# Cross-attention loop: the broadcast of the softmax reciprocals and the output projection moved behind the attention product, with the broadcast in the score banks

## The chip, the cores and the metric

The kernel runs on one core of a Trainium2 chip. The metric is the device time of one execution in microseconds. Engines are named as in the profile: PE is TensorE (PEld its weight loads), DVE is VectorE, ACT is ScalarE, POOL is GpSimd, SP is SyncE, which issues most DMAs.

## The reference

The function is a cross-attention layer with a residual, then a mixture-of-experts layer with a residual. Cut to what matters:

```python
# x: (4, 256, 128) queries, ctx: (4, 256, 128), 16 heads of 64
xn, ln = layer_norm(ctx, g_x, b_x), layer_norm(layernorm(x), g_l, b_l)
q = split_heads(ln @ Wq) * 64 ** -0.5
k, v = split_heads(concat([xn, ln]) @ Wkv)        # 512 keys
attn = softmax(where(mask, q @ k.T, -max), axis=-1)
out = layer_norm(merge_heads(attn @ v) @ Wout, g_o, b_o)
x = x + out
# then 64 experts (top 8 by affinity) and a shared expert, silu, hidden width 64
x = x + ffn(layernorm(x))
```

## The kernel before

Everything is in fp32 accuracy; an operand that would lose too much is split into a high and a low part (fp32r, or fp16 for the probabilities and v), and each product is three matmuls: high by high, high by low, low by high.

**Stages.** An opening computes v for all keys, then comes the attention loop, then the output's layer norm and the router, then the experts (32 tiles of two experts, `up`, `down`, `spread(f)`, `weigh`). The change touches the attention loop alone.

**The attention loop.** `STEPS` is 32: 8 pairs of heads times 4 batches. One step is one pair of heads in one batch: 256 queries by 512 keys for two heads, that is `TILES` = 4 score tiles of 128 queries by 512 keys. Tile t is query half t // 2, head t % 2. For step i:
- `keys(i)`, `queries(j)` on PE (lines 711 to 713) make K, and Q for two steps at a time, so `queries` runs in every other iteration. ACT takes them out as `k_hi`, `q_hi`, DVE makes `k_lo` (`k_low`, L1192) and `q_lo` (`q_low`, L1197).
- `scores(i, 0)` makes tiles 0 and 1, `scores(i, 1)` tiles 2 and 3 (L767), six matmuls each, the two heads in the two halves of the array's rows. DVE's `mask_scores(i, t)` (L1162, in the profile CUSTOM_DVE_ANT_0, with its `neg_max`) adds the mask, writes `sc` and takes the row's extreme. ACT turns it into `prob` with `exp(i, t)` (L540).
- Tiles 0 to 2 are split into fp16 by POOL (`split`, L407 and L409) and transposed by a DMA that SP issues (L329, semaphores `s_turned`). Tile 3 is transposed by PE (`turn_last`, L836) and taken out by ACT (L556) and DVE (`last_low`, L1185).
- `attend(i)` (L811) is probabilities by v, 24 matmuls into the first half of AV_BANK.
- `invert(i)` (DVE, L1171) takes the reciprocals of the row sums. `spread_inverse(i)` (PE, L825, four matmuls of 64 output rows, eight records in the profile) broadcasts them over the partitions, and `normalise_out(i)` (DVE) copies that to `rinv_sb` (L1176) and multiplies `attend`'s output by it into `ao` (L1180). `project(i)` (PE, L848) multiplies `ao` by Wout and accumulates in OUT_BANK.

**The order** on each engine is the order of the code; an engine waits at an instruction until its semaphores have come. PE's loop at pass i holds scores of step i, `turn_last` of i-1, `attend` and `spread_inverse` of i-2, `project` of i-3 and `keys` of i+2. PE has 8 PSUM banks: the score tiles rotate through three of them (2, 3, 4), so a `scores` waits until DVE has masked the tile that held the bank (`s_masked`):

```python
            def scores(i, qt):

                at = i % 2 * S + qt * P
                taken = i * TILES + 2 * qt + 2 - SCORE_BANKS
                if taken > 0:
                    pe.wait_ge(s_masked, taken)
```

After the loop, `turn_out` (L860) transposes the projected output, DVE takes the moments (L1073), and `normalise_out` and `project` of step 31 follow.

## Time and profile before

| | us |
|---|---|
| time before, median of 3 runs (405.96 to 408.53) | 408.36 |
| profiled execution | 408.53 |
| its span | 406.7 |
| PE busy | 352.8 (87%) |
| DVE busy | 304.1 (75%) |
| ACT busy | 269.5 (66%) |
| POOL busy | 260.3 (64%) |
| mean granted PE clock | 0.954 of full |

The shares are averages over stages with different limits, so the attention loop has to be read from windows and from the timeline. In the timeline a row has the start in us, the time in us, engine, line, operation, what it writes and reads with shapes, how many merged, and in brackets how long the engine had been idle and what ended that. For PE and PEld the numbers behind the names ("64\*128") are the rows and columns of the array that the group uses. "issue" means that the engine waited for nothing that the profile shows.

### The profile page before, as it was taken

The numbers are of one execution on the slowest core, as the hardware profiler recorded it, in microseconds if no ns is written. First come the engines' busy times: TensorE is split into PE (matmuls) and PEld (weight loads), VectorE is DVE, ScalarE is ACT, GpSimd is POOL, SyncE is SP. The second block draws the span as 40 slices with busy tenths as digits, with TensorE's granted clock in tenths as the row PEclk, the third lists the DMA queues.
The fourth block names the chain that finished last, engine by engine and source line by source line (L and its number), as shares of the span: only waits on it lengthen the run. The fifth ranks groups of instructions, "written<-read, shape, count | busy, mean of one in ns | idle before, by whom it ended". The sixth has DMA issues, their size and how long they took to land.

```text
span 406.7 us, 7794 instructions
## 1 busy us (share of the span) xinstructions
PE 352.8 (87%) x2369; PEld 242.2 (60%) x2369; DVE 304.1 (75%) x712; ACT 269.5 (66%) x547; POOL 260.3 (64%) x348
## 2 busy tenths in 40 slices
PE   0269796999999999999999999732899999999996
PEld 0247363666666666666666666421666777777774
DVE  2889676878878778777778778428578777778895
ACT  3469686778777787786768877504586666666681
POOL 4224312878889698888587988903126777766692
PEclk9999879999999999999999999965589999999999
DMA  8300030898998989789898799930000000000001
GB/s 247 76 0 1 18 61 0 143 166 122 176 142 134 151 144 172 135 123 178 176 162 144 119 192 133 169 40 1 1 2 0 0 0 0 0 0 0 2 0 53
DMA packets 121123, 34.40 MB, mean 85 GB/s; under 512 B 110976, under 2 KB 120704, under 8 KB 121088
## 3 DMA queue, kind: packets, MB, share of 16 engines
q1 hardware_dynamic: 120656, 32.39, 46.7%
q10 hardware_dynamic: 432, 1.57, 1.2%
q8 instruction: 18, 0.29, 0.3%
q14 instruction: 17, 0.14, 0.1%
HBM read 8.26 MB, written 0.52 MB: 22 GB/s over the span
## 4 chain that ended last, share of the span: by engine, by line
PE 51%; DMA 14%; POOL 12%; DVE 11%; issue 6%; ACT 5%; SPq 0%; DVEq 0%; POOLq 0%; ACTq 0%
DMA pT<-p 12%; PE ps L711 10%; PE ps L712 9%; PE ps L713 9%; POOL p L409 7%; PE ps L767 6%; PE ps L811 5%; POOL p L407 5%; PE ps L952 4%; DVE v L1205 3%; DMA tok<-in_ctx 2%; PE ps L848 2%; PE ps L836 2%; PE ps L825 2%; ACT v L572 2%
## 5 line engine op out<-in xcount | busy, mean ns | idle before, releaser
L409 POOL TENSOR_TENSOR p<-prob,p 128x512 f16<-128x512 f32 x96 | 111.7, 1164 | 7.7
L1162 DVE CUSTOM_DVE_ANT_0 sc<-ps,mask_add 128x512 f32<-128x512 f32 x128 | 83.3, 689 | 34.3 <-PE ps L767 32.8
L540 ACT ACTIVATE prob<-sc,p_bias 128x512 f32<-128x512 f32 x128 | 91.6, 717 | 8.4 <-POOL p L409 6.7
L407 POOL CAST p<-prob 128x512 f16<-128x512 f32 x96 | 58.6, 611 | 51.9 <-ACT prob L540 29.2
L1355 DVE TENSOR_TENSOR h<-h,ps 128x1024 f32<-128x1024 f32 (+1 forms) x32 | 39.1, 1221 | 18.9 <-PE ps L952 17.6
L811 PE MATMUL ps<-pT,v 128*64 128x256 f16 x768 | 49.3, 279 | 4.1 <-DMA pT<-p 4.0
L811 PEld LDWEIGHTS ps<-pT,v 128*64 128x64 f16 x768 | 40.5, 111 | 9.7 <-issue 8.8
L548 ACT ACTIVATE p_bias<-neg_max,ln_range 128x2 f32<-128x2 f32 x64 | 18.5, 290 | 41.5 <-DVE neg_max L1162 41.4
L665 ACT ACTIVATE h<-ps 128x1024 f32 (+1 forms) x32 | 32.8, 1027 | 17.6 <-PE ps L713 17.6
L434 POOL CAST wu_hi<-wup_s 128x128 fp32r (+1 forms) x30 | 25.9, 864 | 25.2 <-PE ps L713 24.9
L672 ACT ACTIVATE h_hi<-h 128x1024 fp32r (+1 forms) x26 | 27.6, 1061 | 13.1 <-PE ps L713 12.1
L767 PE MATMUL ps<-k_hi,q_hi 64*128 64x512 f32 x128 | 31.9, 494 | 2.3 <-DVE neg_max L1162 1.3
L1359 DVE TENSOR_TENSOR h_lo<-h,h_hi 128x1024 fp32r<-128x1024 f32 x26 | 31.8, 1224 | 0.0
L848 PE MATMUL ps<-ao,wo_s 128*128 128x256 f32 x64 | 22.8, 438 | 8.3 <-DVE ao L1180 8.2
L711 PE MATMUL ps<-xf_hi,wu_hi 128*128 128x512 f32 x60 | 28.8, 480 | 0.0
L1205 DVE SCALAR_TENSOR_TENSOR v<-ps,range_v,v 128x512 f16<-128x512 f32 x32 | 23.0, 748 | 6.9 <-ACT v L572 6.6
L1185 DVE TENSOR_TENSOR pT<-ps,pT 128x512 f16<-128x512 f32 x32 | 21.7, 679 | 8.4 <-ACT pT L556 8.3
L767 PE MATMUL ps<-k_lo,q_hi 64*128 64x512 f32 x128 | 25.4, 392 | 0.0
L767 PE MATMUL ps<-k_hi,q_lo 64*128 64x512 f32 x128 | 25.3, 391 | 0.0
L572 ACT ACTIVATE v<-ps,range_v 128x512 f16<-128x512 f32 x32 | 21.2, 691 | 5.9 <-PE ps L713 2.8
L712 PE MATMUL ps<-xf_lo,wu_hi 128*128 128x512 f32 x60 | 24.0, 400 | 0.0
L713 PE MATMUL ps<-xf_hi,wu_lo 128*128 128x512 f32 x60 | 23.9, 399 | 0.0
(198 smaller groups left out, 787.1 us busy)
## 6 DMA issues: line engine op xcount, KB each, us to landing
wup_s<-in_L_ffn_W_up SPq DMA_DIRECT2D x8, 256.0 KB, 3.8
wdn_s<-in_L_ffn_W_down SPq DMA_DIRECT2D x8, 256.0 KB, 4.0
pT<-p SPq DMA_TRANSPOSE x96, 3.3
wkv_s<-in_L_xattn_Wkv ACTq DMA_DIRECT2D x2, 512.0 KB, 6.1
x_in<-in_x SPq DMA_DIRECT2D x2, 256.0 KB, 7.4
tok<-in_ctx SPq DMA_DIRECT2D x4, 128.0 KB, 8.1
wq_s<-in_L_xattn_Wq ACTq DMA_DIRECT2D x1, 512.0 KB, 8.4
wo_s<-in_L_xattn_Wout SPq DMA_DIRECT2D x1, 512.0 KB, 5.3
```

Of the source, the lines that this page charges most:

```text
L407: pool.tensor_copy(p16[:, t, 0, :], prob[:, t, :]).then_inc(s_phi, 1)
L409: pool.tensor_tensor(p16[:, t, 1, :], prob[:, t, :], p16[:, t, 0, :], ALU.subtract).then_inc(s_plo, 1)
L540: act.activation(prob[:, t, :], sc[:, t, :], ACT.Exp, bias=p_bias[:, t:t + 1], scale=-1.0, accum_out=p_sum[:, i % 2, t:t + 1]).then_inc(s_ ...
L665: act.activation(h_all[:, bass.ds(f * T, T)].rearrange("p (a c) -> p a c", a=2), ps[:, U_BANK + 2 * u:U_BANK + 2 * u + 2, :], ACT.Silu).th ...
L711: pe.matmul(o, a_hi, b_hi, start=start, stop=False, skip_group_check=skip)
L712: pe.matmul(o, a_hi, b_lo, start=False, stop=False, skip_group_check=skip)
L713: return pe.matmul(o, a_lo, b_hi, start=False, stop=stop, skip_group_check=skip)
L767: mm = pe.matmul(ps[:, score_bank(i, 2 * qt + head), :], a[rows, i // 2 % 2, at:at + P], c[rows, i % 2, :], start=(n == 0), stop=(n == 2), ...
L811: mm = pe.matmul(ps[cut, AV_BANK, 0:S], v16[:, b * KT + j, v, pair * P + head * DH:pair * P + (head + 1) * DH], pT[:, i % 2, head, p * KT ...
L1162: return dve.tensor_tensor_reduce(sc[:, t, :], ps[:, score_bank(i, t), :], mask_add[:, step(i)[2], :], -SCALE, -LEAST, ALU.add, ALU.min, n ...
L1205: dve.scalar_tensor_tensor(out=v16[:, here[1], 1, here[2]], in0=ps[:, v_bank(n), :], scalar=range_v[:, 6:7], in1=v16[:, here[1], 0, here[2 ...
L1355: dve.tensor_tensor(hv, hv, ps[:, CW_BANK:CW_BANK + 2, :], ALU.mult).then_inc(s_h, 1)
```

## The change

The broadcast of the reciprocals no longer writes into AV_BANK but takes a turn in the rotation of the three score banks: the list `turns` holds, for each pass, the four score tiles and then the broadcast of step i-2, and `turn_before` gives whoever had the bank before, three turns earlier. On PE `spread_inverse(i-2)` and `project(i-3)` move from between the two `scores` to behind `attend(i-2)`; `attend` now waits itself until the `ao` of the step before is made. On DVE the copy to `rinv_sb` is a function of its own, `take_inverse`, behind the fourth mask, and the product into `ao` (`normalise_out`) moves to the head of the next round.

```diff
--- before.py
+++ after.py
@@ -179,8 +179,18 @@
 
             return i // (STEPS // 2), i % (STEPS // 2) // 2, 2 * (i // (STEPS // 2)) + i % 2
 
-        def score_bank(i, t):
-            return SCORE_BANK + (i * TILES + t) % SCORE_BANKS
+        turns = [(what, i, t) for i in range(STEPS + 2)
+                 for what, t in [("score", t) for t in range(TILES) if i < STEPS] + [("spread", 0)]
+                 if what == "score" or i >= 2]
+        turns = [(what, i - 2 if what == "spread" else i, t) for what, i, t in turns]
+
+        def turn_bank(*what):
+            return SCORE_BANK + turns.index(what) % SCORE_BANKS
+
+        def turn_before(*what):
+
+            n = turns.index(what) - SCORE_BANKS
+            return turns[n] if n >= 0 else None
 
         def v_bank(n):
 
@@ -758,16 +768,25 @@
             def scores(i, qt):
 
                 at = i % 2 * S + qt * P
-                taken = i * TILES + 2 * qt + 2 - SCORE_BANKS
-                if taken > 0:
-                    pe.wait_ge(s_masked, taken)
+                for head in range(2):
+                    follow(turn_before("score", i, 2 * qt + head))
                 for n, (a, c) in enumerate(((q_hi, k_hi), (q_hi, k_lo), (q_lo, k_hi))):
                     for head in range(2):
                         rows = slice(head * DH, (head + 1) * DH)
-                        mm = pe.matmul(ps[:, score_bank(i, 2 * qt + head), :], a[rows, i // 2 % 2, at:at + P],
+                        mm = pe.matmul(ps[:, turn_bank("score", i, 2 * qt + head), :], a[rows, i // 2 % 2, at:at + P],
                                        c[rows, i % 2, :], start=(n == 0), stop=(n == 2), skip_group_check=True)
                         if n == 2:
                             mm.then_inc(s_score, 1)
+
+            def follow(earlier):
+
+                if earlier is None:
+                    return
+                what, i, t = earlier
+                if what == "score":
+                    pe.wait_ge(s_masked, i * TILES + t + 1)
+                else:
+                    pe.wait_ge(s_rbsb, i + 1)
 
             pe.wait_ge(s_squares, 2)
             pe.matmul(ps[:, OUT_BANK, 0:2], ones[:, :], range_v[:, 0:2], start=True, stop=True).then_inc(s_range, 1)
@@ -804,6 +823,8 @@
                 for t in range(DMA_TILES):
                     pe.wait_ge(s_turned[t], 16 * (i + 1))
                 pe.wait_ge(s_lastTlo, i + 1)
+                if i:
+                    pe.wait_ge(s_ao, i)
                 terms = [(j, v, p) for v, p in ((0, 0), (0, 1), (1, 0)) for j in range(KT)]
                 for n, (j, v, p) in enumerate(terms):
                     for head in range(2):
@@ -817,12 +838,11 @@
             def spread_inverse(i):
 
                 pe.wait_ge(s_rinv, i + 1)
-                if i:
-                    pe.wait_ge(s_ao, i)
+                follow(turn_before("spread", i, 0))
                 for qt in range(QT):
                     for head in range(2):
                         t = qt * 2 + head
-                        mm = pe.matmul(ps[head * DH:(head + 1) * DH, AV_BANK, S + qt * P:S + (qt + 1) * P],
+                        mm = pe.matmul(ps[head * DH:(head + 1) * DH, turn_bank("spread", i, 0), qt * P:(qt + 1) * P],
                                        p_rinv[:, i % 2, t:t + 1].broadcast_to([P, DH]), ident[:, :],
                                        start=True, stop=True)
                 mm.then_inc(s_rb, 1)
@@ -871,16 +891,14 @@
                     pe.wait_ge(s_klo, i + 1)
                     pe.wait_ge(s_qlo, i // 2 + 1)
                     scores(i, 0)
-                if i >= 3:
-                    project(i - 3)
-                if i >= 2:
-                    spread_inverse(i - 2)
-                if i < STEPS:
                     scores(i, 1)
                 if i <= STEPS:
                     turn_last(i - 1)
                 if i >= 2:
                     attend(i - 2)
+                    spread_inverse(i - 2)
+                if i >= 3:
+                    project(i - 3)
                 if i + 2 < STEPS:
                     keys(i + 2)
                     if i % 2 == 0:
@@ -1159,7 +1177,7 @@
                 if i:
                     dve.wait_ge(s_exp, (i - 1) * TILES + t + 1)
                 dve.sem_inc(s_held, 1)
-                return dve.tensor_tensor_reduce(sc[:, t, :], ps[:, score_bank(i, t), :],
+                return dve.tensor_tensor_reduce(sc[:, t, :], ps[:, turn_bank("score", i, t), :],
                                                 mask_add[:, step(i)[2], :], -SCALE, -LEAST, ALU.add, ALU.min,
                                                 neg_max[:, t:t + 1]).then_inc(s_masked, 1)
 
@@ -1170,10 +1188,16 @@
                     dve.wait_ge(s_rb, i - 1)
                 dve.reciprocal(p_rinv[:, i % 2, :], p_sum[:, i % 2, :]).then_inc(s_rinv, 1)
 
+            def take_inverse(i):
+
+                dve.wait_ge(s_rb, i + 1)
+                if i:
+                    dve.wait_ge(s_ao, i)
+                dve.tensor_copy(rinv_sb[:, :], ps[:, turn_bank("spread", i, 0), 0:S]).then_inc(s_rbsb, 1)
+
             def normalise_out(i):
 
                 dve.wait_ge(s_av, i + 1)
-                dve.tensor_copy(rinv_sb[:, :], ps[:, AV_BANK, S:2 * S]).then_inc(s_rbsb, 1)
                 dve.wait_ge(s_rbsb, i + 1)
                 if i:
                     dve.wait_ge(s_wout, i)
@@ -1265,21 +1289,26 @@
                 ins.then_inc(s_xh, 1)
 
             for i in range(1, STEPS):
+                if i >= 3:
+                    normalise_out(i - 3)
                 mask_scores(i, 0)
                 mask_scores(i, 1)
                 if i + 1 < STEPS:
                     k_low(i + 1)
                 mask_scores(i, 2)
                 mask_scores(i, 3)
+                if i >= 2:
+                    take_inverse(i - 2)
                 if i + 1 < STEPS and i % 2 == 1:
                     q_low((i + 1) // 2)
                 invert(i - 1)
                 last_low(i - 1)
-                if i >= 2:
-                    normalise_out(i - 2)
+            normalise_out(STEPS - 3)
+            take_inverse(STEPS - 2)
             invert(STEPS - 1)
             last_low(STEPS - 1)
             normalise_out(STEPS - 2)
+            take_inverse(STEPS - 1)
             variances(0)
             inverse_std(4, (s_std2, 1), 0)
             centre_and_gain(0)
```

The order that results on PE, in a pass without `queries`, before. The names are read as output, then inputs: `k_hi,q_hi` are scores, `ao,wo_s` is `project`, `ident,p_rinv` is `spread_inverse`, `ident,prob` is `turn_last`, `pT,v` is `attend`, `kv_hi,wk_hi` is `keys`.

```order
L767 MATMUL ps<-k_hi,q_hi 128x512 x2
L767 MATMUL ps<-k_lo,q_hi 128x512 x2
L767 MATMUL ps<-k_hi,q_lo 128x512 x2
L848 MATMUL ps<-ao,wo_s 128x256
L825 MATMUL ps<-ident,p_rinv 64x128 x4
L767 MATMUL ps<-k_hi,q_hi 128x512 x2
L767 MATMUL ps<-k_lo,q_hi 128x512 x2
L767 MATMUL ps<-k_hi,q_lo 128x512 x2
L836 MATMUL ps<-ident,prob 128x128 x4
L811 MATMUL ps<-pT,v_76 64x256 x24
L711 MATMUL ps<-kv_hi,wk_hi 128x512
```

And in the changed kernel:

```order
L776 MATMUL ps<-k_hi,q_hi 128x512 x2
L776 MATMUL ps<-k_lo,q_hi 128x512 x2
L776 MATMUL ps<-k_hi,q_lo 128x512 x2
L776 MATMUL ps<-k_hi,q_hi 128x512 x2
L776 MATMUL ps<-k_lo,q_hi 128x512 x2
L776 MATMUL ps<-k_hi,q_lo 128x512 x2
L856 MATMUL ps<-ident,prob 128x128 x4
L832 MATMUL ps<-pT,v_76 64x256 x24
L845 MATMUL ps<-ident,p_rinv 64x128 x4
L868 MATMUL ps<-ao,wo_s 128x256
L721 MATMUL ps<-kv_hi,wk_hi 128x512
```

The six rows of scores now stand together, and `spread_inverse` and `project` stand between `attend` and `keys`.

DVE in a round with `q_low`, before, from the third mask to the first mask of the next round, with the semaphores that each waits for (`sc,neg_max` is a mask, `p_rinv` is `invert`, `pT<-ps,pT` is `last_low`):

```order
L1162 ISA sc,neg_max<-ps,mask_add 128x512 [waits s_score,s_exp]
L1162 ISA neg_max 128x1
L1162 ISA sc,neg_max<-ps,mask_add 128x512 [waits s_score,s_exp]
L1162 ISA neg_max 128x1
L1197 TENSOR_TENSOR q_lo<-ps,q_hi 128x512 [waits s_qhi]
L1171 RECIPROCAL p_rinv<-p_sum 128x4 [waits s_rb,s_exp]
L1185 TENSOR_TENSOR pT<-ps,pT 128x4x128 [waits s_lastThi]
L1176 COPY rinv_sb<-ps 128x256 [waits s_av]
L1180 TENSOR_TENSOR ao<-ps,rinv_sb 128x256 [waits s_wout,s_rbsb]
L1162 ISA sc,neg_max<-ps,mask_add 128x512 [waits s_score,s_exp]
```

And in the changed kernel:

```order
L1180 ISA sc,neg_max<-ps,mask_add 128x512 [waits s_score,s_exp]
L1180 ISA neg_max 128x1
L1180 ISA sc,neg_max<-ps,mask_add 128x512 [waits s_score,s_exp]
L1180 ISA neg_max 128x1
L1196 COPY rinv_sb<-ps 128x256 [waits s_ao,s_rb]
L1221 TENSOR_TENSOR q_lo<-ps,q_hi 128x512 [waits s_qhi]
L1189 RECIPROCAL p_rinv<-p_sum 128x4 [waits s_rb,s_exp]
L1209 TENSOR_TENSOR pT<-ps,pT 128x4x128 [waits s_lastThi]
L1204 TENSOR_TENSOR ao<-ps,rinv_sb 128x256 [waits s_wout,s_rbsb,s_av]
L1180 ISA sc,neg_max<-ps,mask_add 128x512 [waits s_score,s_exp]
```

The copy to `rinv_sb` has moved ahead of `q_low` and waits for `s_rb`, the end of `spread_inverse`; the product into `ao` stays just ahead of the first mask.

PE's second `scores` of a pass in the changed kernel, with its waits:

```order
L776 MATMUL ps<-k_hi,q_hi 128x512 [waits s_masked,s_qlo,s_klo]
L776 MATMUL ps<-k_hi,q_hi 128x512
L776 MATMUL ps<-k_lo,q_hi 128x512 x2
L776 MATMUL ps<-k_hi,q_lo 128x512 x2
L776 MATMUL ps<-k_hi,q_hi 128x512 [waits s_masked,s_rbsb]
L776 MATMUL ps<-k_hi,q_hi 128x512
L776 MATMUL ps<-k_lo,q_hi 128x512 x2
L776 MATMUL ps<-k_hi,q_lo 128x512 x2
```

Where `project` stood before, this group waits for `s_masked` (the mask of tile 0 of the same step) and `s_rbsb` (the copy of step i-3).

## Rows read from the trace of the kernel before

**Rows 1.** Busy time, share of the span and instructions of TensorE.
```profile
PE 352.8 (87%) x2369; PEld 242.2 (60%) x2369; DVE 304.1 (75%) x712; ACT 269.5 (66%) x547; POOL 260.3 (64%) x348
```

**Rows 2.** Timeline of PE's weight loads, iteration 16 and the next start.
```profile
157.38 0.19 PEld L767 LDWEIGHTS ps<-k_hi,q_hi 64*128 64x128 f32 x2 [0.36 <-issue]
...
158.27 0.30 PEld L848 LDWEIGHTS ps<-ao,wo_s 128*128 128x128 f32 x2 [0.36 <-DVE ao L1180]
158.90 0.42 PEld L825 LDWEIGHTS ps<-ident,p_rinv 128*64 128x64 f32 x8 [0.33 <-issue]
159.49 0.19 PEld L767 LDWEIGHTS ps<-k_hi,q_hi 64*128 64x128 f32 x2 [0.17 <-DVE neg_max L1162]
...
160.38 0.42 PEld L836 LDWEIGHTS ps<-ident,prob 128*128 128x128 f32 x4 [0.37 <-issue]
160.97 1.23 PEld L811 LDWEIGHTS ps<-pT,v 128*64 128x64 f16 x24 [0.17 <-issue]
162.40 0.19 PEld L711 LDWEIGHTS ps<-kv_hi,wk_hi 128*128 128x128 f32 x1 [0.20 <-issue]
...
162.97 0.19 PEld L711 LDWEIGHTS ps<-kv_hi,wq_hi 128*128 128x128 f32 x1
...
163.98 0.19 PEld L767 LDWEIGHTS ps<-k_hi,q_hi 64*128 64x128 f32 x2 [0.36 <-issue]
```

**Rows 3.** Windows of four iterations: us, busy us (instructions), PEclk, DMA share, GB/s.
```profile
76.34:101.38 25.04, 25.04 (x219) 16.40 (x218) 20.02 (x54) 19.08 (x53) 20.37 (x24) 1.00 0.92 144
...
201.67:227.57 25.90, 25.27 (x219) 16.43 (x218) 19.22 (x52) 17.86 (x47) 20.99 (x25) 1.00 0.87 148
```

**Rows 4.** Timeline of PE's weight loads, iterations 1 and 2.
```profile
64.78 0.19 PEld L767 LDWEIGHTS ps<-k_hi,q_hi 64*128 64x128 f32 x2 [0.36 <-issue]
...
66.72 0.19 PEld L767 LDWEIGHTS ps<-k_hi,q_hi 64*128 64x128 f32 x2 [1.40 <-DVE neg_max L1162]
...
67.63 0.42 PEld L836 LDWEIGHTS ps<-ident,prob 128*128 128x128 f32 x4 [0.37 <-issue]
68.02 0.19 PEld L711 LDWEIGHTS ps<-kv_hi,wk_hi 128*128 128x128 f32 x1
...
69.90 0.22 PEld L767 LDWEIGHTS ps<-k_hi,q_hi 64*128 64x128 f32 x2 [1.35 <-issue]
...
71.84 0.19 PEld L767 LDWEIGHTS ps<-k_hi,q_hi 64*128 64x128 f32 x2 [0.60 <-DVE neg_max L1162]
```

**Rows 5.** Timeline of DVE, the copy and a first mask around iteration 16.
```profile
157.25 0.41 DVE L1176 COPY rinv_sb<-ps 128x256 f32<-128x256 f32 x1
...
158.56 0.69 DVE L1162 CUSTOM_DVE_ANT_0 sc<-ps,mask_add 128x512 f32<-128x512 f32 x1 [0.43 <-PE ps L767]
```

**Rows 6.** Step 16's exponential and step 31's S0 (timeline), the chain, transposes.
```profile
160.23 0.72 ACT L540 ACTIVATE prob<-sc,p_bias 128x512 f32<-128x512 f32 x1
...
251.17 0.19 PEld L767 LDWEIGHTS ps<-k_hi,q_hi 64*128 64x128 f32 x2 [0.20 <-issue]
...
260.64 0.62 POOL p L407
...
261.33 1.17 POOL p L409
...
263.08 4.58 DMA pT<-p
...
267.90 2.77 PE ps L811 x24
...
pT<-p SPq DMA_TRANSPOSE x96, 3.3
```

**Rows 7.** Windows of 2 us around two pauses of PE.
```profile
46.00:48.00 2.00, 0.44 (x2) 0.01 (x1) 0.00 (x0) 2.00 (x6) 1.08 (x2) 1.00 0.00 0
48.00:50.00 2.00, 1.12 (x3) 0.83 (x3) 1.92 (x6) 0.62 (x2) 1.92 (x3) 0.55 0.00 1
...
68.00:70.00 2.00, 1.06 (x8) 0.60 (x6) 2.00 (x7) 1.97 (x7) 1.40 (x2) 1.00 0.00 0
```

## The prediction

> **What bounds the kernel now.** I name TensorE's groups of one step by letters: S0 and S1 are `scores(i,0)` and `scores(i,1)`, O is `project`, R is `spread_inverse`, T is `turn_last`, A is `attend`, K is `keys`, Q is `queries`. "Iteration i" is the pass of TensorE's loop that starts with S0 of step i. I read the shares first [rows 1]: TensorE is busy for 87% of the span, so the question is which stretch of TensorE the change touches. That is the attention loop, from iteration 1 (S0 at 64.78 us [rows 4]) to the last A at 267.90 [rows 6]. The windows say what limits it [rows 3]: the four iterations from 76.34 to 101.38 take 25.04 us and TensorE is busy for 25.04 of them. In 201.67 to 227.57 four take 25.90, with 25.27 busy: 0.9 us of waits show, the only ones of size in the 28 iterations from S0 of step 3 to S0 of step 31. The loop is bound by TensorE's own row of work; DVE, ACT, POOL and the transposing DMAs follow its pace.
>
> The weight loads of iteration 16 [rows 2] give each group's price, as the time from its first load to the next group's first load: S0 0.89 (157.38 to 158.27), O 0.63, R 0.59, S1 0.89, T 0.59, A 1.43, K with Q 1.58, in all 6.60 us. Two iterations take 12.52 (half of 25.04), so the one without Q takes 5.92, and K alone costs 0.90: Q's three matmuls add 0.68. K's three are worth as much, and the other 0.22 of its 0.90 is the price of the passage from K to S0. The rows show such an idle stretch of the weight port (0.17 to 0.37) ahead of every group whose array shape (64\*128, 128\*128 or 128\*64) is another than that of the group before, and none at Q, which has K's shape. In iteration 1 K follows T, both 128\*128: T costs 0.39 there (67.63 to 68.02), without idle, against 0.59 before A [rows 2, 4]. So a passage costs 0.20 to 0.22.
>
> **What moves, and what it uncovers.** Before, O and R stand between S0 and S1; S1 starts 2.11 us after S0 (157.38 to 159.49). S1 has to wait for a bank: it has four score tiles for three banks, so its second tile takes the bank of S0's first, and DVE must have masked that one. DVE starts this mask 1.18 us after S0's start (158.56) [rows 5]. What the pair S0, S1 costs with too little between them is shown by the two iterations at the start of the loop [rows 4]. In iteration 1 nothing stands there: 64.78 to 66.72, 1.94 us, with 1.40 of idle put down to DVE's `neg_max`. In iteration 2 R alone stands there: 69.90 to 71.84, again 1.94, with 0.60 idle. So S0's start to S1's start has a floor of 1.94 us however little is issued in it, and today O and R (0.63 + 0.59) fit into it almost for nothing.
>
> The change takes both out of that place and puts them behind A. The wait on the first tile's mask stays: in the new sequence of turns, tile 3 of a step is three turns after tile 0 of the same step. S1's other wait (the copy of the reciprocals of step i-3) is a whole iteration old. Per iteration then:
> S0 to S1: 2.11 becomes 1.94, a gain of 0.17.
> O and R outside the wait: +0.63 + 0.59 = +1.22.
> Passages between array shapes: there are seven before (S0-O, O-R, R-S1, S1-T, T-A, A-K, K-S0) and four after (S1-T, T-A, R-O, K-S0). A's 1.43 and O's 0.63 include a passage that they lose, since R has A's shape and K has O's: -2 x 0.20 = -0.40. What S0 loses lies inside the 1.94 and gives nothing.
> Sum: -0.17 + 1.22 - 0.40 = **+0.65 us an iteration**, S1 and T and K as they were. If both passages are paid all the same it is +1.05, the upper bound; with 0.22 for each it is +0.61, the lower. I take the value of the two rows in which a group is followed by one of its own shape.
>
> Iterations 3 to 29 are 27: 27 x 0.65 = 17.6. Iteration 2 had no O, and its S0-S1 was already 1.94: R outside costs 0.59 - 0.20 = 0.4. Iteration 30 has no K behind O, so O pays its passage: 0.85. Together 18.8 us from S0 of step 1 to S0 of step 31. Against this, the 0.9 us of waits go, since a longer iteration leaves them slack.
>
> **DVE.** It keeps its count of instructions, but two are split up: the copy (0.41) now stands behind the fourth mask and waits for R, the product (0.42) moves to the next round's head. Queued behind the copy are `q_low` (odd rounds), `invert`, `last_low`, the product and the next first mask. Counted from S0: A would start at 1.94 + 0.89 + 0.59 = 3.42 and R at 3.42 + 1.23 = 4.65; it has passed at 5.24, so the copy starts at about 5.3. It takes 0.41, and `q_low` 0.69 like any DVE operation on 128x512 here [rows 5]: done at 6.4. The next S0 waits for it, and TensorE arrives at 5.92 + 0.65 = 6.57. So the wait is just covered, by 0.1 to 0.2 us. Behind it `last_low` (0.69) and the product (0.41) end at about 7.5, ahead of the next mask at 6.57 + 1.18 = 7.75. I price DVE at zero; if my R is 0.1 to 0.3 late, 14 odd iterations make it 1 to 4 us.
>
> **Edits with nothing to pay.** A's new wait for `ao` of the step before: that product now stands at the head of DVE's round, some 2.4 us before A. R's wait for a mask: S0's second tile, masked before A starts. S0's waits come half a step later than before, on the fourth mask of the round before, which ends at about 4.5 of 6.6. ACT and POOL have the same work over a longer time. POOL's splits each also wait for their last transpose to land (3.3 us median [rows 6]): a longer iteration only helps. No DMA is issued in another place.
>
> **The end of the loop gives something back.** Today the splits of step 31 are late: POOL is behind, and A of step 31 starts 16.7 us after S0 (251.17 to 267.90) [rows 6]. In step 16 the first exponential starts 2.85 after S0 (157.38 to 160.23) and takes 0.72. A split takes 1.86 (260.64 to 262.50). From S0 of step 31: first split at 3.7, three splits 5.5, then a DMA of 3.3 (the median) to 5.2 (262.50 to 267.66, today's last): A at 12.5 to 14.4. That is 2.3 to 4.2 earlier. But R of step 31 and O of step 30, which filled time before A, now stand behind it and ahead of `turn_out`, which everything after waits for. They cost 0.59 + 0.63 = 1.2, or double that, 2.4, if the clock has halved in the wait before A. The copy of the last reciprocals (0.4) leaves the path. Net between -3.4 and -0.3 (-4.2 + 1.2 - 0.4; -2.3 + 2.4 - 0.4); I take **-1.6**, nearer to the late end, since this DMA is a slow one today.
>
> **Sum.** The profiled execution took 408.53 us (span 406.7, and the median of the three runs is 408.36, so it stands for them). 18.8 - 0.9 - 1.6 = +16.3: **425 us**.
>
> **The rivals.**
> *Fewer drains win (faster).* Place: the passages between shapes. Price: three fewer at 0.20 is -0.6 an iteration, 27 times, -16, giving 392. For it: the idle stretches of [rows 2] are real, and POOL (3 x 1.86 = 5.6 us an iteration) would still just keep up. It decides if S1 can start right behind S0, that is, if the first mask is not what holds it. Against: two iterations out of two show 1.94 with the same wait [rows 4]. Chance 3%.
> The page behind this rival is the Trainium skill, "TensorEngine Tiling (Array Packing)", section Key Properties: a change of tiling mode, unlike a change of tile, drains TensorE. The trace agrees that a change of shape costs, at 0.20 to 0.22 us, and by that rule alone the new order would give the 392.
> *No passage is saved.* 1.05 instead of 0.65: 27 x 0.4 = 11 more, 436. For it: A's and R's operands differ in type. Against: T and K differ in what they do and follow one another without a gap all the same [rows 4]. Chance 5%.
> *DVE becomes the bound in odd iterations*, since `q_low` sits behind a copy that waits for R. 0.3 to 0.5 for 14 iterations: 429 to 432. Chance 11%.
> *The clock falls* because TensorE now waits 1.0 to 1.2 us in every iteration. It fell after a pause in which TensorE was busy for 0.44 us of 2 (then a mean clock of 0.55), but it stayed full around the two waits of 1.4 us in [rows 4], where TensorE was busy for 1.06 of 2 us [rows 7]. A loop at half clock in places: 440 or more. Chance 3%.
> *The end gives back nearly all.* If A of step 31 came 12 us earlier the sum would be within 1%; the floor of 12.5 after S0 forbids it, and with it no mechanism that I see ends there. Chance 2%.
>
> **How the numbers follow.** My forecast holds 76%, at 425. Its own uncertainty is the tail (423 to 426) and the price of a passage (1 us less at most). The range of 8 in 10 takes in DVE's rival and leaves out the drains' win and most of a falling clock: 420 to 434. A measurement of this kernel tells about 1% from no change. Faster by over 1%: 3%. Within 1%: 2%. Slower: 95%.
>
> **What would show it.** In the profile after: S0 to S1 1.94 us with an idle of about 1.0 before S1, put down to DVE's `neg_max`, in all iterations; no idle ahead of R and of K; iterations of 6.6 and 7.2 us; A of step 31 about 13 us after S0 of that step. TensorE's busy share falls in the loop to about 85%. I am wrong if S1 starts sooner than 1.9 after S0, if S0 waits for `q_low`, or if the granted clock in the loop is below 1.

## The result, and the profile after

The changed kernel takes 426.62 us, median of 4 runs (425.93 to 428.25), against 407.95 for the kernel before in the same comparison: ratio 1.047, 95% interval 1.042 to 1.052. It is slower. 425 was forecast, with a range of 420 to 434.

The page of the changed kernel, its span and its busy times (us, share, instructions), against [rows 1]:

```profile
span 425.7 us, 7889 instructions
PE 344.8 (81%) x2369; PEld 248.4 (58%) x2369; DVE 301.8 (71%) x712; ACT 273.7 (64%) x547; POOL 259.6 (61%) x348
```

The span grew by 19.0 us (406.7 to 425.7), while every engine issues the same instructions as before. So the time went into waits. This profiled execution took 427.53 us, 0.9 above the median.

The timeline of PE's weight loads in iteration 14 of the changed kernel (it has Q, like iteration 16 in [rows 2]), to the start of iteration 15:

```profile
155.59 0.19 PEld L776 LDWEIGHTS ps<-k_hi,q_hi 64*128 64x128 f32 x2 [0.37 <-issue]
...
157.59 0.22 PEld L776 LDWEIGHTS ps<-k_hi,q_hi 64*128 64x128 f32 x2 [1.47 <-issue]
...
158.50 0.42 PEld L856 LDWEIGHTS ps<-ident,prob 128*128 128x128 f32 x4 [0.36 <-issue]
159.09 1.23 PEld L832 LDWEIGHTS ps<-pT,v 128*64 128x64 f16 x24 [0.17 <-issue]
160.32 0.47 PEld L845 LDWEIGHTS ps<-ident,p_rinv 128*64 128x64 f32 x8
160.96 0.30 PEld L868 LDWEIGHTS ps<-ao,wo_s 128*128 128x128 f32 x2 [0.17 <-issue]
161.28 0.19 PEld L721 LDWEIGHTS ps<-kv_hi,wk_hi 128*128 128x128 f32 x1
...
161.97 0.19 PEld L721 LDWEIGHTS ps<-kv_hi,wq_hi 128*128 128x128 f32 x1
...
162.98 0.18 PEld L776 LDWEIGHTS ps<-k_hi,q_hi 64*128 64x128 f32 x2 [0.36 <-issue]
```

Read it as the distance from one group's start to the next. S0 (155.59) to S1 (157.59) is 2.00 us. Nothing is issued in between, and the weight port idles 1.47 us ahead of S1. Before, 2.11 us held S0, O and R. O and R now stand behind A. They start with no idle (R) or 0.17 (O), and K follows O with none. The iteration takes 7.39 us, against 6.60.

Two rows of the table of waits (total us, times, longest) name the wait. The loads' own row, 55.6 us, is put down to "issue", so the matmuls' row is the one to read:

```profile
DVE rinv_sb L1196 <- PE ps L845: 39.7, 32, 5.9
...
PE ps L776 <- DVE neg_max L1180: 32.9, 31, 1.1
```

S1's matmuls wait 31 times, in all 32.9 us, for a mask that DVE has to finish. The other row, DVE's copy waiting for R, is larger and costs nothing, as the next view shows.

DVE's timeline at an odd iteration whose next S0 is at 169.70:

```profile
168.49 0.42 DVE L1196 COPY rinv_sb<-ps 128x256 f32<-128x256 f32 x1 [1.01 <-PE ps L845]
168.83 0.68 DVE L1221 TENSOR_TENSOR q_lo<-ps,q_hi 128x512 fp32r<-128x512 f32 x1
...
170.88 0.69 DVE L1180 CUSTOM_DVE_ANT_0 sc<-ps,mask_add 128x512 f32<-128x512 f32 x1 [0.38 <-PE ps L776]
```

`q_low` ends at 169.51 and S0 starts at 169.70. The first mask starts 1.18 us after S0, as before, with 0.38 us to spare on DVE. S1 starts 0.13 us after that mask's 0.69 us.

Four windows of the changed kernel (us, busy us of PE, PEld, DVE, ACT, POOL, granted clock, DMA share, GB/s): four iterations, and three stretches of iteration 2:

```profile
78.39:106.57 28.18, 23.95 (x219) 17.18 (x218) 19.78 (x54) 19.61 (x51) 20.84 (x25) 1.00 0.70 131
70.00:72.00 2.00, 0.96 (x8) 0.55 (x8) 1.41 (x4) 1.82 (x5) 1.92 (x3) 1.00 0.24 46
72.00:74.00 2.00, 2.00 (x10) 1.25 (x10) 1.57 (x4) 1.54 (x4) 1.92 (x4) 0.58 0.83 153
74.00:76.00 2.00, 2.00 (x22) 1.51 (x22) 0.74 (x4) 1.89 (x7) 1.92 (x3) 0.57 0.82 151
```

Against [rows 3], four iterations take 28.18 us in the place of 25.04. PE is busy for 23.95 of them, not for all. The DMA engines, with the same transposes, fall from a share of 0.92 to 0.70. The granted clock in the loop is 1.00. In iteration 2 it is near half, the 1.2 GHz level, from 72 to 76, after a stretch with 0.96 busy of 2. The loads of that stretch show the price:

```profile
71.90 0.22 PEld L776 LDWEIGHTS ps<-k_hi,q_hi 64*128 64x128 f32 x2 [1.44 <-DVE neg_max L1180]
...
73.20 0.71 PEld L856 LDWEIGHTS ps<-ident,prob 128*128 128x128 f32 x4 [0.65 <-issue]
74.25 1.93 PEld L832 LDWEIGHTS ps<-pT,v 128*64 128x64 f16 x24 [0.33 <-issue]
76.18 0.47 PEld L845 LDWEIGHTS ps<-ident,p_rinv 128*64 128x64 f32 x8
```

S1 takes 1.30 there, T 1.05 and A 1.93, where an iteration at full clock has 0.92, 0.59 and 1.23: 1.5 us lost.

The end of the loop in the changed kernel, S0 and A of step 31 and `turn_out`, against [rows 6]:

```profile
274.59 0.19 PEld L776 LDWEIGHTS ps<-k_hi,q_hi 64*128 64x128 f32 x2 [0.33 <-issue]
...
287.70 1.07 PEld L832 LDWEIGHTS ps<-pT,v 128*64 128x64 f16 x12 [3.67 <-issue]
...
291.39 0.57 PEld L880 LDWEIGHTS ps<-ident,outT 128*128 128x128 f32 x4
```

A starts 13.1 us after S0, not 16.7. The 19.0 us of the span, by stretches of the two timelines, each stretch from the end of the one before: to S0 of step 1, -0.05. To S0 of step 3, +2.1. To S0 of step 31, +21.4 (174.8 to 196.2). To A of step 31, -3.6. To `turn_out`, +1.0. The rest, which the change doesn't touch, -1.8.

### The profile page after: what moved, and what is told of

It reads as the page before. It is cut to its first block, busy times and chain, and to the rows that moved or that the text cites. A ratio compares the mean times of both kernels' runs of the same rounds, so it can differ in the third digit from the quotient of the medians.

```text
span 425.7 us, 7889 instructions
## 1 busy us (share of the span) xinstructions
PE 344.8 (81%) x2369; PEld 248.4 (58%) x2369; DVE 301.8 (71%) x712; ACT 273.7 (64%) x547; POOL 259.6 (61%) x348
## 4 chain that ended last, share of the span: by engine, by line
PE 70%; DVE 12%; issue 7%; ACT 5%; DMA 3%; POOL 1%; DVEq 0%; SPq 0%; ACTq 0%
PE ps L776 14%; PE ps L832 11%; PE ps L721 10%; PE ps L722 10%; PE ps L723 10%; PE ps L868 5%; PE ps L856 4%; PE ps L970 3%; PE ps L845 3%; DVE v L1229 3%; DMA tok<-in_ctx 2%; DVE sc L1180 2%; ACT v L582 1%; DVE stats L1091 1%; DMA pT<-p 1%
## 5 line engine op out<-in xcount | busy, mean ns | idle before, releaser
L776 PE MATMUL ps<-k_hi,q_hi 64*128 64x512 f32 x128 | 31.9, 488 | 33.8 <-DVE neg_max L1180 32.9
L776 PEld LDWEIGHTS ps<-k_hi,q_hi 64*128 64x128 f32 x128 | 12.9, 183 | 58.6 <-issue 55.6
L1196 DVE COPY rinv_sb<-ps 128x256 f32<-128x256 f32 x32 | 13.6, 425 | 39.7 <-PE ps L845 39.7
L682 ACT ACTIVATE h_hi<-h 128x1024 fp32r (+1 forms) x26 | 27.6, 1061 | 13.1 <-PE ps L723 12.1
L776 PE MATMUL ps<-k_hi,q_lo 64*128 64x512 f32 x128 | 26.5, 395 | 0.0
L776 PE MATMUL ps<-k_lo,q_hi 64*128 64x512 f32 x128 | 26.4, 394 | 0.0
L571 ACT ACTIVATE k_hi<-ps 128x512 fp32r<-128x512 f32 x32 | 19.1, 598 | 8.9 <-PE ps L723 8.9
```

The costliest lines, as they stand in the source:

```text
L776: mm = pe.matmul(ps[:, turn_bank("score", i, 2 * qt + head), :], a[rows, i // 2 % 2, at:at + P], c[rows, i % 2, :], start=(n == 0), stop=( ...
```

## Experiments

All times are medians, with the ratio to the kernel before on the same chip and its 95% interval. "Loop" is the mean iteration from S0 of step 3 to S0 of step 30 in the profiled execution: 6.29 us before, 7.04 after. The letters are those of the prediction.

**PE's order alone.** The kernel before with O and R behind A. R keeps its place in AV_BANK, DVE keeps its order and the score banks rotate as before. The waits go with the groups: A now waits for `ao` of the step before, and DVE's copy waits for R.

```diff
                     scores(i, 0)
-                if i >= 3:
-                    project(i - 3)
-                if i >= 2:
-                    spread_inverse(i - 2)
                 if i < STEPS:
                     scores(i, 1)
@@
                     attend(i - 2)
+                    spread_inverse(i - 2)
+                if i >= 3:
+                    project(i - 3)
```

> The kernel before with only TensorE's order changed: O and R behind A, the broadcast still in the second half of AV_BANK, DVE's order as before, the copy waiting for R. Theory 1 (the bank's wait between S0 and S1 is uncovered): S0 to S1 1.94 to 2.0 us with an idle of about 1 us, iterations of 6.7 and 7.4, 424 to 428 us, as the changed kernel. Rival (the cost is in the other half of the change, the fifth user of the three score banks and the copy on DVE that waits for R): 406 to 411, near the kernel before.

425.82 us, ratio 1.046 (1.039 to 1.052), loop 6.95. Its weight loads, S0 and S1 of one iteration:

```profile
161.61 0.19 PEld L767 LDWEIGHTS ps<-k_hi,q_hi 64*128 64x128 f32 x2 [0.36 <-issue]
...
163.54 0.19 PEld L767 LDWEIGHTS ps<-k_hi,q_hi 64*128 64x128 f32 x2 [1.40 <-DVE neg_max L1161]
```

S0 to S1 is 1.93, the forecast's floor, and with the broadcast in its old bank the loss is the changed kernel's. The order on PE is the cause. The turns, the new bank of the broadcast and DVE's new order add nothing that the time can tell; the loop's 0.09 us an iteration is the subject of the next run.

**One wait ahead of a score pair.** The changed kernel waits twice ahead of each pair, once for each tile's bank; the later turn covers both.

```diff
-                for head in range(2):
-                    follow(turn_before("score", i, 2 * qt + head))
+                follow(turn_before("score", i, 2 * qt + 1))
```

> The changed kernel with one wait ahead of each pair of score tiles in place of two (the later of the two; DVE's own order covers the other). In the changed kernel S0 to S1 is 2.00, in the kernel before it was 1.94 in iterations 1 and 2 with one wait. If the second wait instruction costs the 0.06 to 0.09: S0 to S1 1.94, 28 x 0.06 to 0.09 = 1.7 to 2.5 less, 424 to 425. If the 0.06 has another cause (both groups of one shape, or the longer idle): 2.00 as before and 426.6, no change.

425.52 us, ratio 1.048 (1.042 to 1.053): the time doesn't tell it from the changed kernel. Its profile does:

```profile
161.27 0.19 PEld L775 LDWEIGHTS ps<-k_hi,q_hi 64*128 64x128 f32 x2 [0.36 <-issue]
...
163.22 0.19 PEld L775 LDWEIGHTS ps<-k_hi,q_hi 64*128 64x128 f32 x2 [1.41 <-DVE neg_max L1179]
...
164.10 0.42 PEld L855 LDWEIGHTS ps<-ident,prob 128*128 128x128 f32 x4 [0.36 <-issue]
```

S0 to S1 is 1.95 and S1 0.88 here. The loop takes 6.95 in the place of 7.04, so the second wait instruction costs 0.09 us an iteration, 2.4 us in the loop of the profiles. The kernels with two waits show 1.99 to 2.01 us from S0 to S1 all through the loop wherever the bank's wait decides, those with one wait 1.93 to 1.95. Iteration 2 runs at full clock in this profile and in that of the order alone (11.98 us from S0 of step 1 to S0 of step 3 in both, 13.66 in the changed kernel).

**O back between the score pairs.** The changed kernel with `project` where it was, R left behind A.

```diff
                     scores(i, 0)
+                if i >= 3:
+                    project(i - 3)
+                if i < STEPS:
                     scores(i, 1)
@@
                     spread_inverse(i - 2)
-                if i >= 3:
-                    project(i - 3)
```

> The changed kernel with O alone put back between S0 and S1. Theory 1: S0 to S1 stays at 2.00, since O (0.63) fits into the wait, and 0.4 us of idle is left; the iteration without Q is 2.00 + 0.92 + 0.59 + 1.23 + 0.64 + 0.90 = 6.28 against 6.72, so 28 x 0.43 = 12 less than the changed kernel: 413 to 416. Rival (drains are what counts; O between S0 and S1 adds two passages of 0.2 and takes none away from the rest): 428 to 432. Rival (DVE and banks): 426, no change.

420.56 us, ratio 1.034 (1.029 to 1.039), loop 6.77. It gains 6 us where 11 to 14 were expected, so the expectation missed. PE's weight loads of this kernel, from K (179.40) of an odd iteration to S1 of the next:

```profile
179.40 0.19 PEld L721 LDWEIGHTS ps<-kv_hi,wk_hi 128*128 128x128 f32 x1 [0.17 <-issue]
...
180.61 0.22 PEld L776 LDWEIGHTS ps<-k_hi,q_hi 64*128 64x128 f32 x2 [0.68 <-issue]
...
181.59 0.30 PEld L868 LDWEIGHTS ps<-ao,wo_s 128*128 128x128 f32 x2 [0.42 <-DVE ao L1205]
182.61 0.21 PEld L776 LDWEIGHTS ps<-k_hi,q_hi 64*128 64x128 f32 x2 [0.72 <-issue]
```

and DVE's row of the same time:

```profile
179.86 0.68 DVE L1222 TENSOR_TENSOR q_lo<-ps,q_hi 128x512 fp32r<-128x512 f32 x1
```

`q_low` ends at 180.54 and S0 starts at 180.61: K lasts 1.21 in the place of 0.90, and then O waits 0.42 for `ao`. That is the mechanism of the prediction's DVE rival. The changed kernel covers it by 0.2 us; with a shorter iteration the cover is gone.

**The same, with `q_low` ahead of the copy.**

```diff
+                if i + 1 < STEPS and i % 2 == 1:
+                    q_low((i + 1) // 2)
                 if i >= 2:
                     take_inverse(i - 2)
-                if i + 1 < STEPS and i % 2 == 1:
-                    q_low((i + 1) // 2)
```

> project_between (the changed kernel with the projection back between S0 and S1) with the queries' low half ahead of the copy of the inverse on VectorE. Theory 1 (in project_between S0 of the odd steps waited for the low half of the queries, which stood behind a copy that waits for PE's R): the K group falls from 1.22 to 0.90 us in the 14 iterations with queries, 14 x 0.32 = 4.5 us less than project_between's 420.6: 415 to 417. Rival (the copy, now later, holds the inverse's bank or the product on VectorE longer, and O or S1 waits that long in its place): 419 to 423.

414.00 us, ratio 1.016 (1.012 to 1.020), loop 6.61. The DVE rival's wait was real and is gone: K lasts 0.90, O starts 0.89 after S0, and S0 to S1 is 1.99. It gains 6.6 us, where 4 to 6 were expected. The loop gives 4.3 of them (forecast 4.5), and 2.1 lie behind S0 of step 31. O's wait for `ao` went too, but S0 to S1 is what it was, so that gained nothing. What is left against before (+0.32 us an iteration) is R outside the bank's wait.

**The bank's wait taken away.** Two kernels without queries after the first two steps, which frees a bank: one with three score banks as in the change, one with four.

```diff
-        SCORE_BANKS = 3
+        SCORE_BANKS = 4
@@
-            return SCORE_BANK + turns.index(what) % SCORE_BANKS
+            return (2, 3, 4, 7)[turns.index(what) % SCORE_BANKS]
```

> Leaves out: every query projection after the first two steps' (the scores of all later steps use the first queries), in the changed kernel; three score banks as in the change. It is the base of the next run. Theory 1 (S1 waits for the mask of the pair before it in its bank): nothing changes between S0 and S1, 2.00 us, and the odd iterations lose the queries' 0.69 us (14 of them): 426.6 - 9.7 = 417, range 413 to 420. Rival (the queries' half of an iteration hides work of POOL or the DMA): little changes, 423 to 427.

> As noq_3banks (same work left out), but with the queries' free bank as a fourth bank for scores and inverse, so that S1 waits for a mask one place further back in the order. Theory 1 (the shared bank's release is what the scores wait for): S1 starts directly behind S0, 0.9 us instead of 2.00, the iterations fall from 6.7 to what bounds next (POOL's 5.4 to PE's 5.6), so about 28 x 0.9 = 25 us less than noq_3banks: 385 to 397. Rival (the wait would be there whatever the bank, since VectorE's masks are late for another reason or ScalarE's exponentials bound the masks): within 1% of noq_3banks.

With three banks 416.06 us, with four 405.80 (ratios to before 1.020 and 0.995, intervals 1.016 to 1.024 and 0.991 to 0.999; both leave work out, so only their difference counts). S0 and S1 with three banks, then with four S0, S1, T and A, in the two kernels' weight loads:

```profile
149.00 0.19 PEld L774 LDWEIGHTS ps<-k_hi,q_hi 64*128 64x128 f32 x2 [0.37 <-issue]
...
151.00 0.21 PEld L774 LDWEIGHTS ps<-k_hi,q_hi 64*128 64x128 f32 x2 [1.46 <-issue]
```

```profile
141.51 0.19 PEld L774 LDWEIGHTS ps<-k_hi,q_hi 64*128 64x128 f32 x2 [0.36 <-issue]
...
142.09 0.19 PEld L774 LDWEIGHTS ps<-k_hi,q_hi 64*128 64x128 f32 x2
...
143.79 0.42 PEld L854 LDWEIGHTS ps<-ident,prob 128*128 128x128 f32 x4 [1.05 <-ACT prob L550]
145.38 1.26 PEld L830 LDWEIGHTS ps<-pT,v 128*64 128x64 f16 x24 [1.17 <-issue]
```

S1 now starts 0.58 us after S0, not 2.00: the shared bank is what holds it. The gain is 10.3 us where some 25 were expected. T and A wait in S1's place, 1.05 and 1.17 us here. The waits of the kernel with four banks tell for whom:

```profile
POOL p L417 <- DMA pT<-p: 22.9, 17, 2.8
ACT prob L550 <- POOL p L419: 22.6, 42, 1.5
```

T waits for an exponential, the exponential for POOL's split, the split for a transpose that has not landed. That is the next bound, at 6.28 us an iteration.

**T and O between the score pairs.** The loss is work taken out of the 2 us under S1's wait. So the reverse was tried: S0, T, O, S1, A, R, K, Q, with `q_low` ahead of the copy (that edit is not shown again). T and K are 128\*128 like O, so T-O is no passage.

```diff
                     scores(i, 0)
-                    scores(i, 1)
                 if i <= STEPS:
                     turn_last(i - 1)
+                if i >= 3:
+                    project(i - 3)
+                if i < STEPS:
+                    scores(i, 1)
                 if i >= 2:
                     attend(i - 2)
                     spread_inverse(i - 2)
-                if i >= 3:
-                    project(i - 3)
```

> The changed kernel in the order S0, T, O, S1, A, R, K, Q, and on DVE q_low ahead of the copy. T and O have one shape, A and R another, so five passages are left (seven before, four in the changed kernel), and 0.39 + 0.63 us of work stands in the wait between S0 and S1. Theory 1: S0 to S1 1.95 to 2.0, S1 0.92, A 1.23, R 0.64, K 0.90: 5.7 and 6.4 us an iteration against 5.92 and 6.60 of the kernel before: 396 to 402 us, faster than both. Rival (POOL at 5.4 to 5.6 us of work an iteration plus the landing of its transposes, or the last mask and exponential that T waits for, holds the loop at the old pace): 403 to 408.

> turn_and_project_between (T and O between the two score pairs, 406.6 us) with one wait ahead of each score pair in the place of two. Theory 1 (PE's order bounds the stretches without stalls, a wait instruction less is worth 0.06 to 0.09 us an iteration there): 402 to 405. Rival (the transposing DMAs, POOL's split and the exponentials bound it, so PE's saving is taken back by a longer wait): 406 to 408. If it is at or under 403 it beats both kernels.

406.62 us (ratio 1.001, 0.998 to 1.004), and with one wait ahead of each pair 406.61 (0.998, 0.995 to 1.002). All of the change's loss is made good and nothing more. Both miss what their first theories gave (396 to 402, and 402 to 405); both lie where the rivals had them. Undisturbed iterations of the second take 5.6 and 6.4 us against 5.92 and 6.60, but there are stalls. SP's row of work and POOL's, in the largest of them:

```profile
194.19 0.58 SPq L345 DMA_DIRECT2D x_res<-in_x  x1
...
197.66 0.47 SPq L351 DMA_DIRECT2D wsd<-in_L_ffn_Ws_down  x1
198.23 4.87 SPq L339 DMA_TRANSPOSE pT<-p  x3
```

```profile
203.19 0.61 POOL L417 CAST p<-prob 128x512 f16<-128x512 f32 x1 [4.92 <-DMA pT<-p]
```

**The late loads spread out.** Seven loads stand in SP's queue ahead of transposes in iteration 20. They are issued one at a time instead (`LATE_AT` is 20, 21, 23, 24, 25, 27, 28), in the kernel before and in the last one:

```diff
-                if i == STEPS // 2 + 4:
-                    load_late()
+                if i in LATE_AT:
+                    if i == LATE_AT[0]:
+                        sp.wait_ge(s_av, STEPS // 2)
+                    LATE_LOADS[LATE_AT.index(i)]().then_inc(s_late, 16)
```

> The kernel before with one edit: the seven late loads that SyncE's queue issues in a row in iteration 20 (194.86 to 198.9 us, ahead of the transposes of the next step) are issued one at a time behind the transposes of iterations 20 to 28. It is the control of the next run. PE's order stands as before and its iterations show at most 0.55 us of idle time near there (S0 1.44 once), so both theories expect little: 406 to 408.5.

> turn_and_project_one_wait with the same spread of the late loads. Theory 1 (its PE order is shorter, 5.8 and 6.3 us an iteration against 5.92 and 6.60, and the saving is lost to a stall of about 6 us behind the seven loads, where POOL waited 4.9 us for a transpose): the stall goes, 406.6 - 4 to 6 = 400 to 403, faster than before. Rival (the transposes and POOL's split bound the middle stretch on the average, so a stall that goes here comes back elsewhere): 405 to 408.

407.12 us (0.998, 0.995 to 1.001) and 405.82 (0.995, 0.992 to 0.998). The largest stall (iteration 23, 10.3 us long) shrank from 4.7 to 1.4 us. The one of 1.5 in iteration 22 stayed, and others of up to 0.5 came, with one of 1.6 in iteration 30, behind the loop as counted here. The loop fell only from 6.27 to 6.18, and the time lies where the rival had it. In the kernel before, the slower iterations after the loads went as well, 1.0 us of the loop in all.

**A ring of four slots for the transposes' source.** `p16` holds three tiles in four slots. POOL may overwrite a tile once its transpose has landed. With all four slots in turn it waits for the transpose of four splits ago, not of three.

```diff
+        def slot(i, t):
+            return (i * DMA_TILES + t) % TILES
@@
-                if i:
-                    pool.wait_ge(s_turned[t], 16 * i)
-                pool.tensor_copy(p16[:, t, 0, :], prob[:, t, :]).then_inc(s_phi, 1)
+                n = i * DMA_TILES + t
+                if n >= TILES:
+                    pool.wait_ge(s_turned[n % TILES], 16 * (n // TILES))
+                pool.tensor_copy(p16[:, slot(i, t), 0, :], prob[:, t, :]).then_inc(s_phi, 1)
```

> The kernel before with p16 used as a ring of its four slots (the fourth was unused) in the place of three fixed ones: POOL's split n waits for transpose n-4 to land, no longer n-3; one semaphore per slot. It is the control of the next run. Theory 1 (PE's order bounds the loop at 6.26 us an iteration, POOL's waits for transposes are hidden): the loop keeps its 6.25 to 6.29; only step 31's splits may come earlier, S0(31) to A(31) 16.7 falls to 13 to 15: 404 to 408. Rival (the transposes pace the loop before as well): the iterations get shorter too, under 403.

> turn_and_project_loads_spread (T and O between the score pairs, one wait ahead of each, late loads spread) with the same ring of four p16 slots. Theory 1 (its loop stays at 6.18 us an iteration although PE's groups add up to 5.8 and 6.3, because POOL waits 13 us for transposes to land before it may overwrite p16): POOL's waits for the transposes nearly go, the loop falls to 6.05 to 6.10 and S0(30) to A(31) from 22.1 to about 19: 399 to 403, faster than before and than every other version. Rival (POOL's own 5.6 us an iteration with its waits for the exponentials, or the rate of the transposes, sets 6.2): 404 to 407.

In the kernel before: 404.81 us, ratio 0.991 (0.988 to 0.994). With the spread loads and T and O between the pairs: **398.09 us, ratio 0.975 (0.971 to 0.979)**, the fastest here and a little under its expectation. What POOL's split waited for (us, times), in the version without the ring and in the one with it:

```profile
  ACT prob L552: 38.5, 11
  DMA pT<-p: 13.0, 13
```

```profile
  ACT prob L557: 41.4, 20
```

In the second the wait for transposes is gone altogether. One iteration of the fastest kernel, in its weight loads:

```profile
154.93 0.19 PEld L782 LDWEIGHTS ps<-k_hi,q_hi 64*128 64x128 f32 x2 [0.36 <-issue]
...
155.99 0.42 PEld L862 LDWEIGHTS ps<-ident,prob 128*128 128x128 f32 x4 [0.53 <-ACT prob L557]
156.38 0.30 PEld L874 LDWEIGHTS ps<-ao,wo_s 128*128 128x128 f32 x2
157.01 0.19 PEld L782 LDWEIGHTS ps<-k_hi,q_hi 64*128 64x128 f32 x2 [0.33 <-DVE neg_max L1187]
...
161.35 0.19 PEld L782 LDWEIGHTS ps<-k_hi,q_hi 64*128 64x128 f32 x2 [0.36 <-issue]
```

S0 to S1 is 2.08 (1.93 in the next iteration) and holds T and O. The order is worth its gain only with the ring: without it (and with the loads spread) -0.5%, the ring without the order -0.9%, all together -2.5%. The kernel before with both the ring and the spread loads was not run, nor the ring with this order and the loads in a row, so the spread's own part in the 2.5% is open. Of the 8.2 us between the two profiles with this order, 4.9 lie in the loop, 2.8 at its end, and 1.6 in iteration 2, which ran partly below full clock in the slower profile; the fastest one starts its loop 1.2 us later.

| kernel | us | ratio | loop, us an iteration |
|---|---|---|---|
| before | 408.0 | 1 | 6.29 |
| after | 426.6 | 1.047 | 7.04 |
| PE's order alone | 425.8 | 1.046 | 6.95 |
| after, one wait | 425.5 | 1.048 | 6.95 |
| after, O back | 420.6 | 1.034 | 6.77 |
| the same, `q_low` first | 414.0 | 1.016 | 6.61 |
| T and O between | 406.6 | 1.001 | 6.25 |
| the same, one wait | 406.6 | 0.998 | 6.27 |
| the same, loads spread | 405.8 | 0.995 | 6.18 |
| the same, ring | 398.1 | 0.975 | 6.00 |
| before, loads spread | 407.1 | 0.998 | 6.25 |
| before, ring | 404.8 | 0.991 | 6.25 |

## Why the prediction came out right, and which terms were off

**The mechanism held.** The forecast rested on one claim: S0 to S1 has a floor set by DVE's first mask, and O and R were under it almost for nothing. The order alone repeats the loss, the fourth bank removes the floor, and other work put under it (T and O) brings the time back.

**The terms of an iteration.** Forecast +0.65. In the rows shown it is +0.79 (6.60 to 7.39).
- S0 to S1: 1.94 forecast, 2.00 measured. The floor in [rows 4] was read where one wait stands ahead of a pair. The change has two, and the diff showed it. The kernel with one wait has 1.93 to 1.95. S1 grew by 0.03 for the same reason. So two terms were mis-sized, the floor of 1.94 and the S1 that was to stay as it was.
- R: 0.59 forecast, 0.64 measured. Its eight loads take 0.47 in the place of 0.42 [rows 2] directly behind A. Why is open.
- The two passages: A 1.23 and O with K 1.32, as forecast (1.23, and 0.43 + 0.90). The passage did go, at 0.20 to 0.21 each. The Trainium skill, "TensorEngine Tiling (Array Packing)", section Key Properties, has a change of tiling mode drain TensorE, and these rows agree as far as a change has a price, those 0.20 to 0.21 us.

Over the 28 iterations to S0 of step 31 these 0.14 us make 3.9 us, and +21.4 was measured where 17.5 was forecast. The 0.9 us of waits that the forecast took off did go. (It read them beside a busy time of 25.27 in 25.90, which is 0.63; the 0.9 is what these four iterations take more than the first four.)

**Iteration 2.** Forecast +0.4 from S0 of step 1 to S0 of step 3, measured +2.1. Some 1.5 of it is the rival of a falling clock, which happened here for some 4 us. By the prediction's own sign, a granted clock below 1 in the loop, that step failed. The forecast had argued from [rows 4] and [rows 7] that the clock stays full around such waits. It doesn't always, and the busy time of the 2 us ahead does not tell when: after the stretch with 0.96 busy of 2 us it fell, while one wait ahead of each pair shows 0.96 and then 1.20 (70 to 74 us) and the order alone 1.07 and 1.06, both at a granted clock of 1.00. Their 11.98 us, against 11.56 before, are the forecast's +0.4. The profiles of the two kernels with O back show the fall again (13.70 and 13.69 us), that of T and O with the loads spread in part (13.15), the other ten do not. With one profile for each kernel it is open what decides it, and if the change makes it likelier. In the loop's steady part, with a wait of 1.06 us in each iteration (32.9 us, 31 times), the clock never fell.

**DVE at zero.** Right, and as narrowly as said: `q_low` ended 0.2 us ahead of S0. The experiment with O between shows what the lost cover costs.

**The end.** Forecast -1.6, measured -4.4, three parts. A of step 31 came 13.1 us after S0, inside the forecast's 12.5 to 14.4, so -3.6; the forecast had taken a value near the late end. R and O ahead of `turn_out`, less the copy, cost 1.0, inside its 0.8 to 2.0. The other -1.8 lies behind `turn_out`, which the change doesn't touch: that stretch takes 134.4 to 137.2 us in the thirteen other profiles, 136.1 in that of before.

So the total is near for two reasons: the right mechanism, and misses that partly cancel. The forecast for the stretch from S0 of step 1 to S0 of step 31 was 5.6 us under what was measured, that for the end 2.8 us over. That the two errors have opposite signs is luck.

**The rivals that fell.** Fewer drains did not win: the two passages gave 0.4 us an iteration, against 1.2 for O and R outside the wait. "No passage is saved" is refuted by A's 1.23 and O's 0.32.

## What to carry to other kernels

Where an engine has to wait for a shared buffer at a fixed point of its row, independent work under that wait is almost free. Moved out of it, it costs its price, less the passages that it saves: here 1.2 less 0.4 us an iteration. Before saving passages, measure what the wait would be with nothing under it: the first iterations of the pipeline, which had less to issue, showed it here. When a better order gains less than its groups add up to, look for the next wait in the chain. Here a fourth slot that was already allocated turned an order worth 0.5% (with the late loads spread) into one of 2.5%.

## What the runs showed that was not expected

- A second wait instruction ahead of a group, on a semaphore met long ago, delayed it by 0.06 us and lengthened it by 0.03, once in each iteration: 7.04 against 6.95 us.
- Seven small loads in SP's queue ahead of three transposes (194.19 to 198.23 us) held POOL for 4.92 us. In the kernel before, the same loads cost the loop 1.0 us in all.
- A transpose takes 3.3 us in the median to land [rows 6], and POOL's waits for it depend on the room that the iteration leaves: 22.3 us in all before, 2.1 in the longer iterations of the changed kernel, 0.5 before with the ring. They need not cost anything: the ring took 21.8 us of them away before, and the time fell by 0.9%, only 1.0 us of it in the loop.
